# Eleven slots at the ends of a pipeline: one half of a small product in each beat, and a second buffer for the transposed input

## The chip, the cores and the metric

The kernel runs on one core of a Trainium2 chip. The metric is the device time of one launch in microseconds (us). Before the change the median of three runs is 1562.19 us (1560.45 to 1562.98).

## The reference

For each of 16 sequences `x` of shape (512, 128), with weights that are shared by all of them:

```
xn  = layernorm(x)
q, k, v = xn Wq + bq, xn Wk + bk, xn Wv + bv            # 16 heads of 8
ctx = softmax(q k^T * SCALE) v                           # "own" attention, 512 x 512 per head
output = ctx Wo + bo
rq  = output Wrq + brq
rctx[p] = softmax(rq rk[p]^T * SCALE) rv[p]              # "past" attention, p = 0, 1, 256 keys each
recursive = mean over p of rctx[p]
gate = sigmoid([output, recursive] Wg + bg)
s   = output * (1 - gate) + recursive * gate
g   = silu( (silu(xn wg^T) * (xn wu^T)) wd^T )           # the second branch, hidden size 384
out = x + s * g
```

`rk` and `rv` come from the past states and are the same for all sequences.

## The kernel before

**Stages and beats.** The work is 32 stages, two for each sequence: its own attention and its past attention. A stage has 64 tiles of 128 x 512 scores (16 heads, four row blocks each), and 16 *beats* of four tiles. Each tile is scored twice. First TensorE writes it into one of three PSUM banks `MX` (L770) and VectorE takes the row maxima (L957); GpSimd splits those maxima into three bf16 parts, TensorE transposes them and SyncE copies them into spare lanes of the stacked queries (`stack_q`, `stack_rq`). Then TensorE scores the tile again with the maxima subtracted, into one of three banks `SC` (L792), ScalarE takes the exponential (L855, `probs`), and TensorE multiplies with the values (L809, bank `CT`). ScalarE copies `CT` out to `U` twice in an own stage and four times in a past stage.

**Slots.** A `Slot` (L119) is 16 beats in which one stage is exponentiated and the maxima of a later stage are taken, four beats behind (`maxima_of`, L129: in beats 0 to 3 the last four of the stage that is exponentiated in this slot, then the first twelve of the next). `first_slots` (L190) writes seven slots by hand, `odd_slot` and `even_slot` (L151, L164) give the steady pairs, and `last_slots` (L239) has the end. I name a slot by the stage that it exponentiates: stage 0 is sequence 0 own, 1 is sequence 1 own, 2 sequence 2 own, 3 past of 0, 4 past of 1; steady slots are 5 to 25; then 26 (past of 12), 27 (own of 14), 28 (own of 15), 29 to 31 (past of 13, 14, 15).

**Small products.** All other matrix products go through one PSUM bank, `Z`: the transposed input (`xnT`), q, k, v, `o` (the output projection), `rq`, `gate`, the second branch (three `ffn gate`, three `ffn up`, one `ffn y` per sequence) and the transposes of the maxima (`max own`, `max past`, two halves each). The field `small` of a slot says which stand behind which beat on TensorE. Since there is one bank, TensorE's next small product waits until the one before was emptied (`free_Z`, L651): by ScalarE for most, by ScalarE's tanh and then VectorE for `ffn gate` and `ffn y`, by VectorE for `ffn up`. Products with an entry in `COLUMN_PARTS` (L140) are done in two halves of 256 columns. In the steady slots the table gives each half its own beat; in the hand-written slots `numbered` and `in_parts` put both halves into the same beat.

**The order on the other engines.** ScalarE takes a beat's small products behind its four exponentials. VectorE takes those of a beat in the next beat, behind the first or second maximum. GpSimd works through `pool` (layer norm, splits of q, k, rq into bf16 parts, `norm own`, `norm past`, `mix`, `gated`), SyncE's DMA queue through `sync`, both strictly in the listed order. `inverses` names the beat at whose end VectorE inverts the softmax sums of the stage before (`invert`, L1008). Those sums come by a chain on SyncE's queue: "keep own 1" stores `U` to memory (L593), "sums own" waits until it landed and loads the rows with the sums (L602), VectorE inverts them (L1010), "turn own" stores and reloads them spread over partitions (L618, L624), and GpSimd multiplies (`norm own`, L1180) into `ctxT`, which `o` reads.

**Stacks.** "stack q", "stack k" and "stack rq" issue eight DMAs each (L525) out of the split parts into `stack_q`, `stack_k` (two buffers each, by the parity of the sequence). They wait until the scores of two sequences before are done.

Of the kernel before, what the change touches and what calls it, by code (L numbers as in the profile page):

```python
# [5 lines left out]
F32 = mybir.dt.float32  # L6
# [7 lines left out]
S = 512  # L14
H = 128
# [161 lines left out]
def numbered(*tasks):  # L177

    return {b: in_parts(name, i) for i, beats in tasks for b, name in beats.items()}
# [10 lines left out]
def first_slots():  # L190
# [13 lines left out]
             numbered((0, {5: "max own 1"}),  # L204
                      (1, {**ffn(0, 1, 2, 3, 4, 6), 7: "ffn y", 13: "max own 0"}),
                      (2, {8: "xnT", 9: "q", 11: "k", **ffn(12, 14, 15)})),
             listed(("max own 1", 0), ("split q", 2), ("max own 0", 1), ("split k", 2)),
             listed(("load x", 3), ("max own 1", 0), ("store g", 1), ("keep own 0", 0), ("max own 0", 1), ("stack q", 2),
                    ("stack k", 2))),
        Slot(("own", 1), ("own", 2),  # L210
             numbered((0, {7: "o", 10: "rq"}), (1, {5: "max own 1"}),
                      (2, {0: "ffn up 1", 2: "ffn gate 2", 3: "ffn up 2", 4: "ffn y", 8: "v", 13: "max own 0"})),
             listed(("max own 1", 1), ("norm own", 0), ("xn", 3), ("max own 0", 2), ("split rq", 0)),
             listed(("keep own 1", 0), ("sums own", 0), ("turn own", 0), ("max own 1", 1), ("store g", 2), ("keep own 0", 1),
                    ("load x", 4), ("max own 0", 2), ("stack rq", 0)), {3: ("own", 0)}),
        Slot(("own", 2), ("past", 0),
             numbered((0, {13: "max past 0"}), (1, {7: "o", 10: "rq"}),
                      (2, {5: "max own 1"}), (3, {2: "xnT", 3: "q", 4: "k", 11: "v", **ffn(12, 14)})),
             listed(("max own 1", 2), ("split q", 3), ("norm own", 1), ("split k", 3), ("max past 0", 0), ("split rq", 1)),
             listed(("keep own 1", 1), ("sums own", 1), ("turn own", 1), ("max own 1", 2), ("stack q", 3), ("stack k", 3),  # L220
                    ("keep own 0", 2), ("max past 0", 0), ("stack rq", 1)), {3: ("own", 1)}),
        Slot(("past", 0), ("past", 1),
             numbered((2, {7: "o", 11: "rq"}), (0, {5: "max past 1"}),
                      (3, {2: "ffn gate 1", 3: "ffn up 1", 9: "ffn gate 2", 10: "ffn up 2"}), (1, {13: "max past 0"})),
# [14 lines left out]
def last_slots():  # L239
# [4 lines left out]
             numbered((L - 3, {5: "max past 1"}), (L - 2, {11: "o", 14: "rq"}),  # L244
                      (L - 1, {1: "v", 2: "ffn gate 2", 3: "ffn up 2", 13: "max own 0"}),
                      (L, {4: "xnT", 7: "q", 8: "k", 9: "v"})) | {0: [("ffn up 3", L - 1)]},
# [3 lines left out]
                    ("stack q", L), ("stack k", L), ("turn past 0", L - 3), ("keep past 2", L - 3), ("max own 0", L - 1)),  # L250
             {3: ("own", L - 2), 11: ("past 0", L - 3)}),
        Slot(("own", L - 1), ("own", L),
             numbered((L - 3, {12: "gate"}), (L - 1, {5: "max own 1", 2: "ffn y"}),
                      (L, {**ffn(3, 4, 6, 8, 11, 14), 13: "max own 0"})),
             listed(("split rq", L - 2), ("max own 1", L - 1), ("norm past", L - 3), ("mix", L - 3), ("max own 0", L),
                    ("gated", L - 3)),
             listed(("keep past 3", L - 3), ("sums past 1", L - 3), ("stack rq", L - 2), ("turn past 1", L - 3),
                    ("store g", L - 1), ("max own 1", L - 1), ("keep own 0", L - 1), ("max own 0", L)), {3: ("past 1", L - 3)}),
        Slot(("own", L), ("past", L - 2),
             numbered((L - 1, {8: "o", 11: "rq"}), (L, {5: "max own 1", 7: "ffn y"}), (L - 2, {13: "max past 0"})),  # L260
             listed(("max own 1", L), ("norm own", L - 1), ("max past 0", L - 2), ("split rq", L - 1)),
             listed(("keep own 1", L - 1), ("sums own", L - 1), ("store out", L - 3), ("turn own", L - 1), ("max own 1", L),
                    ("store g", L), ("keep own 0", L), ("max past 0", L - 2), ("stack rq", L - 1), ("load late", L - 2)),
             {3: ("own", L - 1)}),
        Slot(("past", L - 2), ("past", L - 1),
             numbered((L, {8: "o", 11: "rq"}), (L - 1, {13: "max past 0"}), (L - 2, {5: "max past 1"})),
# [3 lines left out]
                    ("max past 0", L - 1), ("stack rq", L)), {3: ("own", L), 11: ("past 0", L - 2)}),  # L270
        Slot(("past", L - 1), ("past", L),
             numbered((L - 2, {11: "gate"}), (L, {13: "max past 0"}), (L - 1, {5: "max past 1"})),
# [6 lines left out]
             numbered((L - 1, {11: "gate"}),  # L279
                      (L, {5: "max past 1", 9: "ctx past 0", 10: "ctx past 1", 14: "ctx past 2"})),  # L280
# [11 lines left out]
def all_slots():  # L292
    steady = []
    for n in range(FIRST_PAIR, BATCH - 3):
        steady += [odd_slot(n), even_slot(n)]
    return first_slots() + steady + last_slots()


def build(nc, x, xT, past, weights, columns, rows, w_gate, w_up, w_down, out):
    with ExitStack() as ctx:  # L300
# [29 lines left out]
        xnT = sb("xnT", [128, S], F32)  # L330
# [33 lines left out]
        ctxT = sb("ctxT", [128, S], F32)  # L364
# [149 lines left out]
        def _(sp):  # L514
# [32 lines left out]
            def task(name, i):  # L547
# [65 lines left out]
                elif name.startswith("turn"):  # L613
# [5 lines left out]
                    if i > 0:  # L619
                        sp.wait_ge(ctxT_made if which == "own" else out_made, i)  # L620
# [29 lines left out]
        def _(pe):  # L650
# [16 lines left out]
            def small_task(name, i, before):  # L667
# [572 lines left out]
```

## Time and profile before

| | |
|---|---|
| Median of three runs | 1562.19 us (1560.45 to 1562.98) |
| The profiled execution's own time | 1561.2 us |
| Its span | 1559.4 us |
| TensorE busy | 1463.8 us (94%) |
| VectorE busy | 1381.7 us (89%) |
| ScalarE busy | 1258.3 us (81%) |
| GpSimd busy | 622.3 us (40%) |

The profile's page gives busy time per engine, the chain of work that ended last, and groups of instructions. The view of stretches gives the same busy times for windows that one chooses, with the granted clock of TensorE as a share of full speed (1.00 is 2.4 GHz, 0.50 is 1.2 GHz); restricted to one tile it counts that tile's instructions alone. With windows that run from one slot's first exponential to the next's, it is a table of slot lengths. The timeline gives the instructions of an engine in order of time, with the idle time before one and what ended it.

### The profile page before, as it was taken

To read this page: it belongs to the slowest core of one execution; us is meant where nothing else is said; L and a number is where in the kernel's file an instruction comes from. 1 tells how busy PE (TensorE), PEld (TensorE's weight loads), DVE (VectorE), ACT (ScalarE), POOL (GpSimd) and SP (SyncE) were. 2 spreads that over 40 slices of the span, in tenths; PEclk is the share of its full clock that TensorE was granted. 3 is DMA by queue.
4 is the path that set the end of the run, shared out by engine and by line. 5 is a ranking of instruction groups with operands and counts; after the bars stand their busy time and mean duration, and the time that the engine had idled before them with its cause. 6 is when DMAs were issued, how large, how long until landed. Compare 5 with 4: busy or idle time off the path is not lost.

```text
span 1559.4 us, 28125 instructions
## 1 busy us (share of the span) xinstructions
PE 1463.8 (94%) x9680; PEld 445.6 (29%) x9680; DVE 1381.7 (89%) x2368; ACT 1258.3 (81%) x2585; POOL 622.3 (40%) x896
## 2 busy tenths in 40 slices
PE   7998999899999999999999999999999998988886
PEld 6532222222222222222222222222222222322222
DVE  6888998899999999999999999999999997889972
ACT  3377888888888888888888888888888887778886
POOL 4522414344533544453354445335444543202222
PEclk9999999999999999999999999999999999999999
DMA  6304342242433434243343424334342434113320
GB/s 133 76 17 97 75 109 67 74 98 68 106 87 86 92 84 102 67 106 87 86 92 84 102 67 107 87 86 92 85 101 67 107 87 104 44 45 81 82 73 29
DMA packets 128588, 130.09 MB, mean 83 GB/s; under 512 B 37056, under 2 KB 96576, under 8 KB 128448
## 3 DMA queue, kind: packets, MB, share of 16 engines
q1 hardware_dynamic: 128448, 128.31, 34.0%
q8 instruction: 78, 1.28, 0.3%
q14 instruction: 62, 0.51, 0.1%
HBM read 39.72 MB, written 34.01 MB: 47 GB/s over the span
## 4 chain that ended last, share of the span: by engine, by line
PE 69%; DVE 22%; ACT 4%; issue 3%; SPq 2%; DMA 1%; ACTq 0%; POOL 0%; DVEq 0%; POOLq 0%
PE CT L809 27%; PE MX L770 24%; DVE top_past L957 10%; DVE top_own L957 8%; PE Z L750 3%; ACT probs L855 3%; PE Z L745 2%; PE Z L747 2%; SPq L525 2%; DVE hT L1000 1%; PE Z L742 1%; PE Z L736 1%; PE Z L738 1%; PE Z L725 1%; PE Z L722 1%
## 5 line engine op out<-in xcount | busy, mean ns | idle before, releaser
L855 ACT ACTIVATE probs<-SC 128x512 f32<-128x512 f32 x2024 | 1093.5, 604 | 188.7 <-PE SC L792 184.9
L957 DVE TENSOR_REDUCE top_own<-MX 128x1 f32<-128x512 f32 x1000 | 626.4, 682 | 80.9 <-PE MX L770 77.0
L957 DVE TENSOR_REDUCE top_past<-MX 128x2 f32<-128x512 f32 x1024 | 639.9, 683 | 47.7 <-PE MX L770 35.9
L770 PE MATMUL MX<-stack_k,stack_q 64*128 64x512 bf16 x1000 | 311.6, 384 | 29.7 <-DVE top_own L957 24.4
L792 PE MATMUL SC<-stack_q,stack_k 64*128 64x512 bf16 x1024 | 319.8, 383 | 4.0 <-DMA stack_q<-topT_own 3.7
L770 PE MATMUL MX<-stack_rk,stack_rq 64*128 64x512 bf16 x960 | 296.0, 382 | 18.3 <-DVE top_past L957 16.7
L792 PE MATMUL SC<-stack_rq,stack_rk 64*128 64x512 bf16 x960 | 300.8, 382 | 0.2
L809 PE MATMUL CT<-probs,past_values 128*32 128x512 f32 x2048 | 273.6, 606 | 9.4 <-ACT probs L855 5.6
L809 PE MATMUL CT<-probs,values 128*32 128x512 f32 x2048 | 273.4, 606 | 1.6
L770 PEld LDWEIGHTS MX<-stack_k,stack_q 64*128 64x128 bf16 x1000 | 63.1, 94 | 328.0 <-DVE top_own L957 289.8
L1106 POOL CAST top_parts_own<-top_own 128x32 bf16<-128x32 f32 x32 | 6.8, 211 | 360.0 <-DVE top_own L957 360.0
L770 PEld LDWEIGHTS MX<-stack_rk,stack_rq 64*128 64x128 bf16 x960 | 60.6, 93 | 311.3 <-DVE top_past L957 265.9
L1106 POOL CAST top_parts_past<-top_past 128x64 bf16<-128x64 f32 x32 | 7.6, 238 | 275.2 <-DVE top_past L957 275.2
L915 ACT ACTIVATE tanh_f<-Z 128x256 f32<-128x256 f32 x128 | 47.1, 386 | 50.2 <-PE Z L750 25.5
L866 ACT ACTIVATE U<-CT 128x512 f32<-128x512 f32 x96 | 57.5, 599 | 15.0 <-PE CT L809 9.1
L792 PEld LDWEIGHTS SC<-stack_q,stack_k 64*128 64x128 bf16 x1024 | 65.5, 94 | 11.0 <-ACT probs L855 4.4
L809 PEld LDWEIGHTS CT<-probs,past_values 128*32 128x32 f32 x2048 | 40.3, 108 | 98.8 <-ACT probs L855 76.3
L809 PEld LDWEIGHTS CT<-probs,values 128*32 128x32 f32 x2048 | 40.3, 108 | 96.5 <-ACT probs L855 66.0
L747 PE MATMUL Z<-xnT,wffn 128*128 128x256 f32 x192 | 61.9, 418 | 5.0 <-DVE tanh_f L996 3.7
L792 PEld LDWEIGHTS SC<-stack_rq,stack_rk 64*128 64x128 bf16 x960 | 63.0, 93 | 7.8 <-ACT probs L855 5.3
L745 PE MATMUL Z<-xnT,wffn 128*128 128x256 f32 x192 | 62.5, 421 | 1.8 <-DVE hT L1000 0.6
L499 POOL TENSOR_TENSOR inv_past<-tanh_g,inv_past 128x512 f32<-128x512 f32 x15 | 19.1, 1277 | 101.0 <-ACT tanh_g L912 101.0
(148 smaller groups left out, 1421.2 us busy)
## 6 DMA issues: line engine op xcount, KB each, us to landing
u_d<-U SPq DMA_DIRECT2D x92, 256.0 KB, 3.2
stack_q<-parts_q SPq DMA_DIRECT2D x128, 128.0 KB, 3.2
stack_k<-parts_k SPq DMA_DIRECT2D x128, 128.0 KB, 3.3
stack_rq<-parts_rq SPq DMA_DIRECT2D x120, 128.0 KB, 3.3
ctx_past<-u_d SPq DMA_DIRECT2D x60, 128.0 KB
inv_past<-inv_d SPq DMA_DIRECT2D x60, 128.0 KB
x_in<-x SPq DMA_DIRECT2D x16, 256.0 KB, 3.9
g_d<-g_new SPq DMA_DIRECT2D x16, 256.0 KB, 3.7
```

Of the source, the lines that this page charges most:

```text
L499: ops.tensor_tensor(diff, tanh_g[:], diff, ALU.mult).then_inc(gated_steps, 1)
L525: sp.dma_start(dst[:, pos, :], src[2 * D * pos:2 * D * (pos + 1)].rearrange("p l s -> p (l s)")).then_inc(raised[g], 16)
L745: last = nc.tensor.matmul(Zc, wffn[:, 0, n // 2 * 128:(n // 2 + 1) * 128], xnT[:, columns], start=True, stop=True)
L747: last = nc.tensor.matmul(Zc, wffn[:, 1, n // 2 * 128:(n // 2 + 1) * 128], xnT[:, columns], start=True, stop=True)
L750: last = nc.tensor.matmul(Zc, wffn[:, 2, b * 128:(b + 1) * 128], hT[:, b, columns], start=(b == 0), stop=(b == NB - 1))
L770: nc.tensor.matmul((MX[BANK[n]] if wide is None else (MX + SC)[wide])[:], qs[rows, pos, st * 128:(st + 1) * 128], ks[rows, pos, :], start= ...
L792: nc.tensor.matmul((SC[BANK[n]] if wide is None else all_banks[wide])[:], ks[rows, pos, st * 128:(st + 1) * 128], qs[rows, pos, :], start= ...
L809: last = nc.tensor.matmul(CT[32 * u:32 * u + 32, :], vals[:, st, (FIRST_HEAD if kind == "own" else PAST_HEAD)[group] + u, :], probs[:, bea ...
L855: nc.scalar.activation(probs[:, beat % PBUF, u, :], (SC[BANK[n]] if wide is None else all_banks[wide])[:], ACT.Exp, scale=SCALE).then_inc( ...
L866: nc.scalar.activation(U[:, n % 2, :], CT[:], ACT.Copy).then_inc(U_filled[kind], 1)
L915: nc.scalar.activation(tanh_f[:, columns], Zc, ACT.Tanh, scale=2.0 if kind == "ffn y" else 0.5).then_inc(tanh_done[kind], 1)
L957: nc.vector.tensor_reduce(top[kind][:, half, :, u % 2, c, st], (MX[BANK[n]] if maxima_bank(s, n) is None else (MX + SC)[maxima_bank(s, n)] ...
```

## The change

In the slots of stages 0 to 4 and 26 to 31 the table of small products is written anew: each half stands in a beat of its own, and no beat has two. The second branch, which stood in a few beats, is spread: that of sequence 1 now runs through the slots of stages 0 and 1, that of 2 through 1 to 3, that of 3 through 3 and 4, that of 14 and 15 through 26 to 29. The halves move between slots with that. The number of small steps, a full product counted as two and with it the two halves of the maxima:

| slot of stage | 0 | 1 | 2 | 3 | 4 | 26 | 27 | 28 | 29 | 30 | 31 |
|---|---|---|---|---|---|---|---|---|---|---|---|
| before | 27 | 16 | 17 | 14 | 6 | 20 | 18 | 8 | 6 | 4 | 6 |
| after | 16 | 16 | 16 | 16 | 16 | 16 | 16 | 12 | 8 | 4 | 6 |

A steady pair of slots has 16 and 15.

Two changes of buffers go with it. `xnT`, the transposed input, gets a second buffer, since the second branch of one sequence is still running when the next input is transposed; ScalarE's copy into it waits for the second branch and the `v` of two sequences before. For the room, `ctxT` becomes the same memory as `inv_own`; so the reload of `inv_own` in "turn own" waits for `o` of the sequence before and no longer for `ctxT`.

On SyncE's queue "store g" (the store of the second branch) moves: of sequence 1 from the slot of stage 0 to that of stage 2, of sequence 2 from stage 1 to stage 4, of sequence 3 from stage 4 to the first steady slot, of sequence 15 from stage 28 to 29. In the slot of stage 26 "stack k" moves behind "max own 0". On GpSimd's list of stage 0 "split k" and "max own 0" change places. The steady slots are otherwise as before.

```
         Slot(("own", 0), ("own", 1),
-             numbered((0, {5: "max own 1"}),
-                      (1, {**ffn(0, 1, 2, 3, 4, 6), 7: "ffn y", 13: "max own 0"}),
-                      (2, {8: "xnT", 9: "q", 11: "k", **ffn(12, 14, 15)})),
+             {0: [("ffn gate 0", 1)], 1: [("ffn gate 1", 1)], 2: [("ffn up 0", 1)], 3: [("xnT", 2)], 4: [("q 0", 2)],
+              5: [("max own 1", 0)], 6: [("q 1", 2)], 7: [("k 0", 2)], 8: [("k 1", 2)], 9: [("ffn up 1", 1)],
+              10: [("ffn gate 2", 1)], 11: [("ffn gate 3", 1)], 12: [("ffn up 2", 1)], 13: [("max own 0", 1)],
+              14: [("ffn up 3", 1)], 15: [("ffn gate 4", 1)]},
...
-        xnT = sb("xnT", [128, S], F32)
+        xnT = [sb(f"xnT{p}", [128, S], F32) for p in range(2)]
...
-        ctxT = sb("ctxT", [128, S], F32)
+        ctxT = inv_own
...
-                        sp.wait_ge(ctxT_made if which == "own" else out_made, i)
+                        sp.wait_ge(*((filled["o"], 2 * i) if which == "own" else (out_made, i)))
...
-                    nc.scalar.activation(xnT[:], Z[:], ACT.Copy).then_inc(emptied[kind], 1)
+                    if i > 1:
+                        act.wait_ge(filled["ffn up"], 2 * NB * (i - 1))
+                        act.wait_ge(filled["v"], 2 * i - 2)
+                    nc.scalar.activation(xnT[i % 2][:], Z[:], ACT.Copy).then_inc(emptied[kind], 1)
...
+    steady[0].sync.insert(3, ("store g", FIRST_PAIR))
```

**VectorE in the slot of stage 1, up to the inversion.** TENSOR_REDUCE are maxima, the rows that write `tanh_f`, `hT` and `g_new` are VectorE's share of `ffn gate`, `ffn up` and `ffn y`, RECIPROCAL is the inversion of the sums of sequence 0. Before:

```order
L1000 TENSOR_TENSOR hT<-tanh_f,Z 128x256 x2
L957 TENSOR_REDUCE top_own<-MX 128x1 x9
L996 SCALAR_TENSOR_TENSOR tanh_f<-tanh_f,Z 128x256 x2
L957 TENSOR_REDUCE top_own<-MX 128x1 x2
L1010 RECIPROCAL sums_own<-sums_own 128x64
L957 TENSOR_REDUCE top_own<-MX 128x1
L1000 TENSOR_TENSOR hT<-tanh_f,Z 128x256 x2
L957 TENSOR_REDUCE top_own<-MX 128x1 x5
L1005 SCALAR_TENSOR_TENSOR g_new<-tanh_f,Z 128x256 x2
```

After:

```order
L1013 SCALAR_TENSOR_TENSOR tanh_f<-tanh_f,Z 128x256
L974 TENSOR_REDUCE top_own<-MX 128x1 x3
L1017 TENSOR_TENSOR hT<-tanh_f,Z 128x256
L974 TENSOR_REDUCE top_own<-MX 128x1 x4
L1017 TENSOR_TENSOR hT<-tanh_f,Z 128x256
L974 TENSOR_REDUCE top_own<-MX 128x1 x3
L1027 RECIPROCAL sums_own<-sums_own 128x64
L974 TENSOR_REDUCE top_own<-MX 128x1 x14
L1022 SCALAR_TENSOR_TENSOR g_new<-tanh_f,Z 128x256
```

The pairs (`x2`) became single halves, and behind the inversion the next one comes later; the inversion itself stands behind the same maximum, the sixteenth of the slot.

**SyncE's queue from the slot of stage 0 into that of stage 1.** `u_d<-U` is "keep own", `sums_own<-u_d` what the inversion waits for. Before:

```order
L573 DMA g_d<-g_new 128x512 [waits emptied_ffn_y]
L593 DMA u_d<-U 128x512 [waits U_filled_own]
L544 DMA stack_q<-topT_own 8x16x128 [waits emptied_max_own]
L525 DMA stack_q<-parts_q 128x1x512 [waits scored,split_steps_q]
L525 DMA stack_q<-parts_q 128x1x512 x7
L525 DMA stack_k<-parts_k 128x1x512 [waits scored,split_steps_k]
L525 DMA stack_k<-parts_k 128x1x512 x7
L593 DMA u_d<-U 128x512 [waits U_filled_own]
L602 DMA sums_own<-u_d 128x1x64 [waits U_kept_1,U_kept_0]
```

After:

```order
L607 DMA u_d<-U 128x512 [waits U_filled_own]
L558 DMA stack_q<-topT_own 8x16x128 [waits emptied_max_own]
L539 DMA stack_q<-parts_q 128x1x512 [waits scored,split_steps_q]
L539 DMA stack_q<-parts_q 128x1x512 x7
L539 DMA stack_k<-parts_k 128x1x512 [waits scored,split_steps_k]
L539 DMA stack_k<-parts_k 128x1x512 x7
L607 DMA u_d<-U 128x512 [waits U_filled_own]
L616 DMA sums_own<-u_d 128x1x64 [waits U_kept_1,U_kept_0]
```

Only the store of `g` has left; the sixteen stack DMAs, which wait for the last score of stage 0, still stand ahead of the sums.

**SyncE's queue in the slot of stage 26.** `stack_q<-topT_own` brings the first half of the maxima of stage 27. Before:

```order
L525 DMA stack_q<-parts_q 128x1x512 [waits scored,split_steps_q]
L525 DMA stack_q<-parts_q 128x1x512 x7
L525 DMA stack_k<-parts_k 128x1x512 [waits scored,split_steps_k]
L525 DMA stack_k<-parts_k 128x1x512 x7
L618 DMA inv_d<-sums_past 128x64 [waits inverted_past_0]
L628 DMA inv_past<-inv_d 64x1x512 [waits inverses_kept_past_0,out_made]
L628 DMA inv_past<-inv_d 64x1x512
L593 DMA u_d<-U 128x512 [waits U_filled_past]
L544 DMA stack_q<-topT_own 8x16x128 [waits emptied_max_own]
```

After:

```order
L539 DMA stack_q<-parts_q 128x1x512 [waits scored,split_steps_q]
L539 DMA stack_q<-parts_q 128x1x512 x7
L632 DMA inv_d<-sums_past 128x64 [waits inverted_past_0]
L642 DMA inv_past<-inv_d 64x1x512 [waits inverses_kept_past_0,out_made]
L642 DMA inv_past<-inv_d 64x1x512
L607 DMA u_d<-U 128x512 [waits U_filled_past]
L558 DMA stack_q<-topT_own 8x16x128 [waits emptied_max_own]
L539 DMA stack_k<-parts_k 128x1x512 [waits scored,split_steps_k]
L539 DMA stack_k<-parts_k 128x1x512 x7
```

The eight DMAs of "stack k" went from ahead of the maxima to behind them.

## Rows read from the trace of the kernel before

**Rows 1.** The page: busy us (share of the span) xinstructions, of two engines.
```profile
PE 1463.8 (94%) x9680; PEld 445.6 (29%) x9680; DVE 1381.7 (89%) x2368; ACT 1258.3 (81%) x2585; POOL 622.3 (40%) x896
```

**Rows 2.** Stretches, instructions of tile probs alone: window, length, busy (count), clock, DMA.
```profile
65.10:117.00 51.90, 16.11 (x124) 2.49 (x128) 34.71 (x65) 1.00 0.20 46
117.00:169.00 52.00, 16.92 (x128) 2.39 (x124) 34.33 (x65) 1.00 0.35 79
169.00:215.70 46.70, 17.05 (x128) 2.52 (x128) 34.38 (x65) 1.00 0.49 99
215.70:263.30 47.60, 17.05 (x128) 2.52 (x128) 34.11 (x66) 1.00 0.27 74
263.30:310.30 47.00, 17.05 (x128) 2.52 (x128) 33.63 (x65) 1.00 0.32 84
...
946.70:991.80 45.10, 17.04 (x128) 2.52 (x128) 34.95 (x66) 1.00 0.44 96
991.80:1037.60 45.80, 17.05 (x128) 2.52 (x128) 34.61 (x64) 1.00 0.30 83
...
1264.50:1315.50 51.00, 17.05 (x128) 2.52 (x128) 34.56 (x64) 0.99 0.42 103
1315.50:1368.90 53.40, 18.55 (x128) 2.60 (x128) 34.45 (x65) 0.95 0.19 48
1368.90:1415.30 46.40, 17.04 (x128) 2.52 (x128) 33.65 (x64) 1.00 0.17 46
1415.30:1459.30 44.00, 17.05 (x128) 2.52 (x128) 33.60 (x65) 1.00 0.35 91
```

**Rows 3.** The same view, single beats: two ffn-gate halves; y; gate; xnT; two empty.
```profile
964.89:970.34 5.45, 2.13 (x16) 0.32 (x16) 4.36 (x8) 1.00 0.78 142
1008.65:1012.17 3.52, 1.06 (x8) 0.16 (x8) 2.19 (x4) 1.00 0.10 23
978.59:981.86 3.27, 1.06 (x8) 0.16 (x8) 2.16 (x4) 1.00 0.88 169
946.65:949.95 3.30, 1.36 (x12) 0.32 (x16) 2.25 (x5) 1.00 0.88 203
1417.94:1423.28 5.34, 2.13 (x16) 0.32 (x16) 3.90 (x8) 1.00 0.71 194
```

**Rows 4.** Timeline, SyncE's queue (stage 1): start, length, instructions [idle before <-who].
```profile
115.45 5.77 SPq L525 DMA_DIRECT2D stack_q<-parts_q  x8
...
127.51 0.83 SPq L593 DMA_DIRECT2D u_d<-U  x1
131.13 0.52 SPq L602 DMA_DIRECT2D sums_own<-u_d  x1
```

**Rows 5.** Timeline, VectorE's inversions in the slots of stage 1 and stage 2.
```profile
133.25 0.55 DVE L1010 RECIPROCAL sums_own<-sums_own 128x64 f32<-128x64 f32 x1 [3.25 <-DMA sums_own<-u_d]
...
180.28 0.54 DVE L1010 RECIPROCAL sums_own<-sums_own 128x64 f32<-128x64 f32 x1
```

**Rows 6.** Timeline, TensorE's two longest waits: in stage 1, ahead of stage 27.
```profile
134.40 0.39 PE L770 MATMUL MX<-stack_k,stack_q 64*128 64x512 bf16 x1 [2.50 <-DVE top_own L957]
...
1314.89 0.61 PE L792 MATMUL SC<-stack_q,stack_k 64*128 64x512 bf16 x1 [3.68 <-DMA stack_q<-topT_own]
```

**Rows 7.** Waits, whole run: engine line <- waited for: us in total, times, longest us.
```profile
PE SC L792 <- DMA stack_q<-topT_own: 3.7, 1, 3.7
```

**Rows 8.** Stretches around the second of them: all instructions; then probs alone.
```profile
1311.20:1314.10 2.90, 0.01 (x1) 0.00 (x0) 1.50 (x3) 0.73 (x2) 2.67 (x4) 1.00 0.51 185
1314.10:1321.00 6.90, 6.11 (x27) 0.92 (x27) 3.17 (x5) 3.69 (x7) 0.89 (x1) 0.51 0.12 44
...
1315.53:1322.70 7.17, 3.63 (x16) 0.40 (x16) 4.12 (x8) 0.62 0.15 46
```

**Rows 9.** Timeline, SyncE's queue ahead of stage 27, and in the slot of stage 4.
```profile
1311.70 0.63 SPq L544 DMA_DIRECT2D stack_q<-topT_own  x1
...
272.90 0.52 SPq L602 DMA_DIRECT2D sums_past<-u_d  x1
```

More of the change, by code:

```diff
@@ L210, in first_slots @@
+             listed(("max own 1", 0), ("split q", 2), ("split k", 2), ("max own 0", 1)),
+             listed(("load x", 3), ("max own 1", 0), ("keep own 0", 0), ("max own 0", 1), ("stack q", 2), ("stack k", 2))),
         Slot(("own", 1), ("own", 2),
-             numbered((0, {7: "o", 10: "rq"}), (1, {5: "max own 1"}),
-                      (2, {0: "ffn up 1", 2: "ffn gate 2", 3: "ffn up 2", 4: "ffn y", 8: "v", 13: "max own 0"})),
[4 rows of a table added]
              listed(("max own 1", 1), ("norm own", 0), ("xn", 3), ("max own 0", 2), ("split rq", 0)),
-             listed(("keep own 1", 0), ("sums own", 0), ("turn own", 0), ("max own 1", 1), ("store g", 2), ("keep own 0", 1),
+             listed(("keep own 1", 0), ("sums own", 0), ("turn own", 0), ("max own 1", 1), ("keep own 0", 1),
@@ L215, in first_slots @@
                     ("load x", 4), ("max own 0", 2), ("stack rq", 0)), {3: ("own", 0)}),
         Slot(("own", 2), ("past", 0),
-             numbered((0, {13: "max past 0"}), (1, {7: "o", 10: "rq"}),
-                      (2, {5: "max own 1"}), (3, {2: "xnT", 3: "q", 4: "k", 11: "v", **ffn(12, 14)})),
[3 rows of a table added]
              listed(("max own 1", 2), ("split q", 3), ("norm own", 1), ("split k", 3), ("max past 0", 0), ("split rq", 1)),
-             listed(("keep own 1", 1), ("sums own", 1), ("turn own", 1), ("max own 1", 2), ("stack q", 3), ("stack k", 3),
-                    ("keep own 0", 2), ("max past 0", 0), ("stack rq", 1)), {3: ("own", 1)}),
+             listed(("store g", 1), ("keep own 1", 1), ("sums own", 1), ("turn own", 1), ("max own 1", 2), ("stack q", 3),
+                    ("stack k", 3), ("keep own 0", 2), ("max past 0", 0), ("stack rq", 1)), {3: ("own", 1)}),
@@ L255, in last_slots @@
              listed(("split rq", L - 2), ("max own 1", L - 1), ("norm past", L - 3), ("mix", L - 3), ("max own 0", L),
                     ("gated", L - 3)),
[L257 to L258 removed]
+             listed(("keep past 3", L - 3), ("sums past 1", L - 3), ("stack rq", L - 2), ("turn past 1", L - 3), ("max own 1", L - 1),
+                    ("store g", L - 1), ("keep own 0", L - 1), ("max own 0", L)), {3: ("past 1", L - 3)}),
@@ L262, in last_slots @@
              listed(("keep own 1", L - 1), ("sums own", L - 1), ("store out", L - 3), ("turn own", L - 1), ("max own 1", L),
-                    ("store g", L), ("keep own 0", L), ("max past 0", L - 2), ("stack rq", L - 1), ("load late", L - 2)),
+                    ("keep own 0", L), ("max past 0", L - 2), ("stack rq", L - 1), ("load late", L - 2)),
              {3: ("own", L - 1)}),
         Slot(("past", L - 2), ("past", L - 1),
-             numbered((L, {8: "o", 11: "rq"}), (L - 1, {13: "max past 0"}), (L - 2, {5: "max past 1"})),
+             {1: [("ffn y 0", L)], 3: [("ffn y 1", L)], 5: [("max past 1", L - 2)], 7: [("o 0", L)], 8: [("o 1", L)],
+              10: [("rq 0", L)], 11: [("rq 1", L)], 13: [("max past 0", L - 1)]},
```

50 lines of the change are left out of this document (26 added, 24 removed), and 10 rows, old and new, of the table sync.

## The prediction

> **What bounds the kernel now.** I read the page's busy times first. TensorE is at 94% and VectorE at 89% of the span [rows 1]; but both are averages, and what matters is how long a slot takes. So next I cut the run at the first exponential of each slot [rows 2] (64 exponentials lie in each window; a 65th or 66th overlaps its edge). The steady pair takes 45.1 and 45.8 us with 16 and 15 small steps. The first five slots take 51.9, 52.0, 46.7, 47.6 and 47.0, together 245.2 against some 227 for five steady ones; those of stages 26 to 28 take 51.0, 53.4 and 46.4; the one of stage 29, with few small steps, 44.0. The reader is to see two things there: about 32 us stand above the steady pace in the slots that the change rewrites, and an almost empty slot is hardly faster than a full steady one. A beat is held by the loop of the maxima (TensorE fills one of three banks, VectorE empties it), and one half of a product fits beside that loop; a second one in the same beat does not.
>
> **The price of a beat.** Windows from one beat's first exponential to the next's give it [rows 3]: two beats with a half of `ffn gate` each take 5.45 us (2.73 each), a half of `ffn y` 3.52, a half of `gate` 3.27, `xnT` 3.30, two empty beats 5.34 (2.67 each). The remaining kinds follow from whole slots [rows 2]: the odd slot has `xnT`, two halves of `gate` and 13 others, (45.10 - 3.30 - 6.54) / 13 = 2.71; the even one two halves of `ffn y`, an empty beat and 13 others, (45.80 - 7.04 - 2.67) / 13 = 2.78. I take 2.75 for every ordinary half or maxima step. A slot of 16 steps then costs 44.0, plus 0.55 for `xnT`, 0.77 for each half of `ffn y`, 0.52 for each half of `gate`.
>
> **The change, slot by slot (new - old).** The instructions are the same before and after; only their beats change, so the sum is one of slots.
> - Stage 0: 16 steps with `xnT`: 44.55 - 51.9 = -7.3. It loses 11 steps, which go to slots with room.
> - Stage 1: 44.0 + 1.54 = 45.5 without waits. But it has a wait that the change does not touch. SyncE can issue sixteen stack DMAs only when stage 0 is scored, from 115.45 on; "keep own 1" comes 12.06 later, at 127.51, and the sums are loaded at 131.13 [rows 4]. VectorE inverts at 133.25, 16.25 after the slot's first exponential (117.0), and waited 3.25 for it [rows 5], so it was there after 13.0. In the slot of stage 2, whose first four beats are lighter, the inversion comes 180.28 - 169.0 = 11.3 after the start [rows 5], and the new slot of stage 1 has one half in each of them. The queue is as slow as before, so VectorE now waits 16.25 - 11.3 = 5.0. What gets earlier ahead of the inversion is given back in front of it. VectorE's maxima stand behind the inversion, TensorE waits for those, and ScalarE for TensorE.
> - That longer wait has a second price. TensorE stood still for 2.50 in this place [rows 6] and the granted clock stayed at 1.00; it would now stand for 2.50 + (5.0 - 3.25) = 4.25. Ahead of stage 27 it stood for 3.68 [rows 6], and there the clock fell to half (1.2 GHz) for the next 6.9 us; two beats without a small step took 7.17 in that stretch [rows 8] in place of 5.34 [rows 3], 1.83 more. Since 4.25 lies beyond the gap where it fell, I count 1.8. Stage 1 together: 45.5 + 5.0 + 1.8 - 52.0 = +0.3. If the clock stays up it is -1.5.
> - Stage 2: with `xnT` 44.55 - 46.7 = -2.15. Stage 3: with two halves of `ffn y` 45.5 - 47.6 = -2.1.
> - Stage 4: two halves of `ffn y` and two of `gate`, 44.0 + 1.54 + 1.04 = 46.6. It goes from 6 steps to 16 and gains nothing for that, since its full `ffn y` and `gate` are split. The sums here are loaded at 272.90 [rows 9] and land some 2.1 later (131.13 to 133.25), 11.7 after the slot's start at 263.3; VectorE comes after 11.3, so 0.4 of waiting: 47.0 - 47.0 = 0. The store of `g` that is put ahead of that load is issued while the queue waits for "keep" to land anyway; uncovered it would cost one issue, 0.5 (the load's own length).
> - Stage 26: with `xnT` 44.55 - 51.0 = -6.45. The old slot ends with TensorE waiting 3.68 for the maxima of stage 27 [rows 6], the only wait of that kind in the run [rows 7]. Their DMA was issued at 1311.70 [rows 9], behind eight DMAs of "stack k". Eight such issues take 5.8 [rows 4]. With them behind it, the maxima go out when they are ready, behind beat 13 at some 39, land 3.2 later (1311.70 to 1314.89) at 42.5, and are due at 43.0 (TensorE scores a stage's last tile and turns to the next some 1.55 ahead of its first exponential, 115.45 to 117.0). This is tight. What speaks for it is that the steady odd slots have their maxima behind the same beat 13, with two DMAs, and wait for none [rows 7].
> - Stage 27: two halves each of `ffn y` and `gate`, 46.6 - 53.4 = -6.8; in it are the 1.8 of the low clock, which goes with its wait.
> - Stage 28: 12 steps; not under the 44.0 of stage 29: 44.0 - 46.4 = -2.4. Stage 29: two halves of `ffn y` in beats that were empty, 2 x (3.52 - 2.67) = +1.7. Stages 30 and 31 keep their steps: 0.
>
> Sum: -7.3 + 0.3 - 2.15 - 2.1 + 0 = -11.25 at the start, -6.45 - 6.8 - 2.4 + 1.7 = -13.95 at the end, -25.2 in all. The profiled execution took 1561.2; 1561.2 - 25.2 = 1536.0. The median of the runs lies 1.0 above it, so **1537.0**.
>
> The edits of buffers I cost at nothing. The new waits in front of the copy of `xnT` are for products of two sequences before, and those stand at least a slot earlier in the table; bounds: 0 below, and above the issue of a wait, under 0.1 in each of 14 copies. The reload of `inv_own` waits for an `o` that stands a slot earlier too. The in-place multiply on GpSimd has the same size as before.
>
> On the price of the low clock, the trace's row and a page differ. The Trainium skill, page "TensorE: Matmul & The Clock Gate", section "HAM oscillation", reckons the cold penalty as the throttled time times (1 - 1.2/2.4). By that a stretch of 6.9 us would cost 3.4 in the slot of stage 1 and the forecast would be 1538.6 (the stretch that goes is inside the old time of stage 27, whatever it cost there). By the row it is 1.8; in an ordinary beat TensorE waits for a part of the time anyway, so I take the row.
>
> **The rivals.**
> 1. *The wait in stage 1 does not grow.* If the queue got through its sixteen stack DMAs faster, or the sums were there at 11.3, stage 1 would be 45.5: 7 less, **1530**. The queue's times speak against it: nothing ahead of the sums has changed but a store of `g`, issued long before.
> 2. *The maxima of stage 27 still come late.* My margin there is half a microsecond. If TensorE waits as before, 3.7 and 1.8 for the clock come back: **1542.5**. Anything in between is possible, since a wait of a microsecond or two would leave the clock up.
> 3. *The hand-over of `Z` becomes the bound.* With a step in every beat, each waits for the one before through ScalarE and VectorE. Some 115 halves get a beat of their own in these slots; if each cost 0.25 more than 2.75, that is 29, and the kernel is slower than before: **1566**. From 3.0 a beat on this decides. Against it: the steady slots hand over in every beat, at 2.71 to 2.78, and the same kinds follow each other there.
> 4. *The change only moves steps.* The number of steps is the same, and where a full product was followed by an empty beat, splitting it gives nothing. Then only stages 0, 26 and 27 gain, where full products were packed: -7.3 - 6.45 - 6.8 + 0.3 + 1.7 = -18.6, **1543.5**.
>
> **How the numbers follow.** Forecast (each slot within 1 us of its sum, so some 6 in all: 1531 to 1543) 0.70; rival 1 0.08; rival 2 0.08; rival 4 0.07; rival 3 0.04; and 0.03 for a partial hand-over cost around 1555. The range reaches to rivals 1, 2 and 4: **1530 to 1546**. About 0.2% (3 us) is what a measurement can tell here. Faster by more 0.93, within 0.03, slower 0.04.
>
> **What would show it.** Cut by slots, stages 0, 26 and 27 at 44 to 47, and stage 1 still at 51 to 53 with an inversion that waits 5 us and a stretch at half clock behind it; no low clock ahead of stage 27; stage 29 longer by 1.7. If stage 1 is at 46, the step on the queue is wrong; if the ordinary beats of stages 0 to 4 are at 3.0, the price of a half is.

## The result

The changed kernel takes 1534.78 us (median, 1533.65 to 1536.03) against 1561.93 for the kernel before beside it: a ratio of 0.9827, 95% interval 0.981 to 0.9844, or 27 us. The forecast of 1537.0 lies 2.2 above it, inside the range and with the right sign. The profiled execution took 1534.09, with a span of 1532.3.

The page's busy times after the change (us, share of the span, instructions), which answer to [rows 1]:

```profile
PE 1464.3 (96%) x9680; PEld 435.1 (28%) x9680; DVE 1377.2 (90%) x2368; ACT 1258.0 (82%) x2585; POOL 621.1 (41%) x896
```

The instructions are the same in number and the busy times agree within 5 us on every engine but PEld (10 less). So 27 us of waiting have left the span, not 27 us of work. The cuts at the first exponential of each slot, instructions of tile probs alone, answer to [rows 2] (window, length, busy and count of TensorE, weight loads and ScalarE, clock, DMA share, GB/s):

```profile
64.20:107.90 43.70, 15.98 (x120) 2.36 (x120) 34.81 (x64) 1.00 0.22 47
107.90:162.00 54.10, 17.91 (x128) 2.56 (x128) 35.11 (x65) 0.94 0.35 73
162.00:206.00 44.00, 17.04 (x128) 2.51 (x128) 35.00 (x64) 1.00 0.50 105
206.00:252.30 46.30, 17.05 (x128) 2.52 (x128) 35.00 (x64) 1.00 0.29 79
252.30:299.50 47.20, 17.05 (x128) 2.51 (x128) 34.94 (x64) 1.00 0.31 84
...
1162.80:1208.70 45.90, 17.05 (x128) 2.52 (x128) 34.70 (x65) 1.00 0.31 83
1208.70:1253.70 45.00, 17.04 (x128) 2.52 (x128) 34.91 (x65) 1.00 0.44 96
1253.70:1298.70 45.00, 17.10 (x132) 2.58 (x136) 34.91 (x65) 1.00 0.41 104
1298.70:1345.30 46.60, 16.99 (x128) 2.46 (x128) 34.91 (x64) 1.00 0.29 67
1345.30:1389.30 44.00, 17.05 (x128) 2.52 (x128) 34.56 (x65) 1.00 0.15 42
1389.30:1434.00 44.70, 17.05 (x128) 2.52 (x128) 33.94 (x65) 1.00 0.34 94
```

The rows are the slots of stages 0 to 4, a steady pair, and stages 26 to 29. One slot stands out: stage 1, at 54.1 and a clock of 0.94. All others are between 43.7 and 47.2, against 44.0 to 53.4 in [rows 2]. New minus old:

| slot of stage | 0 | 1 | 2 | 3 | 4 | 26 | 27 | 28 | 29 | 30, 31 |
|---|---|---|---|---|---|---|---|---|---|---|
| said | -7.3 | +0.3 | -2.15 | -2.1 | 0 | -6.45 | -6.8 | -2.4 | +1.7 | 0 |
| measured | -8.2 | +2.1 | -2.7 | -1.3 | +0.2 | -6.0 | -6.8 | -2.4 | +0.7 | -1.1 |

The sums are -25.2 said and -25.5 measured (start -11.25 and -9.9, end -13.95 and -15.6). Not foreseen were 0.9 less ahead of the first exponential (64.2 against 65.1) and 0.7 less behind the last. The 21 slots between, 310.3 to 1264.5 before and 299.5 to 1253.7 after, take 954.2 in both.

What is left in stage 1 shows in the timeline (start, length, engine, line, instruction; in brackets the idle time ahead of it and what ended it). SyncE's queue, VectorE's inversion and TensorE's matmul of the maxima, the counterparts of [rows 4 to 6]:

```profile
106.95 6.08 SPq L539 DMA_DIRECT2D stack_q<-parts_q  x8
...
113.14 5.98 SPq L539 DMA_DIRECT2D stack_k<-parts_k  x8
...
119.52 0.49 SPq L607 DMA_DIRECT2D u_d<-U  x1
...
123.21 0.55 SPq L616 DMA_DIRECT2D sums_own<-u_d  x1
...
125.35 0.55 DVE L1027 RECIPROCAL sums_own<-sums_own 128x64 f32<-128x64 f32 x1 [6.02 <-DMA sums_own<-u_d]
...
126.51 0.60 PE L784 MATMUL MX<-stack_k,stack_q 64*128 64x512 bf16 x1 [5.79 <-DVE top_own L974]
```

Read from top to bottom, this is one chain: SyncE spends 12.57 on sixteen issues (106.95 to 119.52), then issues "keep own 1" (3.69 to the load of the sums), then that load (2.14 to the inversion). VectorE has stood for 6.02 and TensorE for 5.79. The chain of work that ended last, in order of time, runs through the same instructions:

```profile
119.52 3.62 DMA u_d<-U
...
123.21 2.12 DMA sums_own<-u_d
...
125.82 0.64 DVE top_own L974
...
126.51 0.60 PE MX L784
```

And behind that wait the clock is at half, as it was in [rows 8] (all instructions; PE, PEld, DVE, ACT, POOL, then the clock):

```profile
124.50:131.40 6.90, 4.89 (x20) 1.50 (x22) 4.17 (x7) 2.13 (x5) 0.67 (x1) 0.51 0.32 86
```

In the slot of stage 26 SyncE's queue now sends the maxima of stage 27 ahead of "stack k", 39.9 us after the slot's start; TensorE's wait of [rows 7] has no counterpart in the waits of the changed kernel. Its first score of stage 27, which reads them, starts 4.5 after that issue with no idle time in front:

```profile
1293.57 0.64 SPq L558 DMA_DIRECT2D stack_q<-topT_own  x1
1294.31 5.75 SPq L539 DMA_DIRECT2D stack_k<-parts_k  x8
...
1298.11 0.39 PE L806 MATMUL SC<-stack_q,stack_k 64*128 64x512 bf16 x1
```

In the slot of stage 27 the change also puts "store g" of sequence 14 behind "max own 1", which the list of moves above leaves out. In neither kernel do the waits show TensorE waiting for that DMA of the maxima.

### The profile page after: what moved, and what is told of

It is laid out like the page before. It is cut to its first block, busy times and chain, and to the rows that moved or that the text cites. A ratio compares the mean times of both kernels' runs of the same rounds, so it can differ in the third digit from the quotient of the medians.

```text
span 1532.3 us, 28192 instructions
## 1 busy us (share of the span) xinstructions
PE 1464.3 (96%) x9680; PEld 435.1 (28%) x9680; DVE 1377.2 (90%) x2368; ACT 1258.0 (82%) x2585; POOL 621.1 (41%) x896
## 4 chain that ended last, share of the span: by engine, by line
PE 72%; DVE 21%; ACT 3%; issue 2%; POOL 1%; SPq 1%; DMA 1%; ACTq 0%; POOLq 0%; DVEq 0%
PE CT L823 28%; PE MX L784 26%; DVE top_past L974 10%; DVE top_own L974 8%; PE Z L764 3%; PE Z L759 2%; ACT probs L869 2%; PE Z L761 1%; PE Z L750 1%; PE Z L756 1%; PE Z L752 1%; PE Z L736 1%; PE Z L739 1%; DVE hT L1017 1%; PE SC L806 1%
## 5 line engine op out<-in xcount | busy, mean ns | idle before, releaser
L761 PE MATMUL Z<-xnT,wffn 128*128 128x256 f32 x192 | 65.3, 424 | 4.0 <-DVE tanh_f L1013 2.2
L759 PE MATMUL Z<-xnT,wffn 128*128 128x256 f32 x192 | 65.6, 426 | 2.5 <-DVE hT L1017 0.6
```

The costliest lines, as they stand in the source:

```text
L759: last = nc.tensor.matmul(Zc, wffn[:, 0, n // 2 * 128:(n // 2 + 1) * 128], xnT[i % 2][:, columns], start=True, stop=True)
L761: last = nc.tensor.matmul(Zc, wffn[:, 1, n // 2 * 128:(n // 2 + 1) * 128], xnT[i % 2][:, columns], start=True, stop=True)
```

## The experiments

The theory: a second half in one beat costs time that an empty beat does not give back (so spreading is what gains at both ends); in the slot of stage 26 the place of "stack k" decides; and stage 1 is held by SyncE's queue ahead of the sums, with the low clock as its consequence. The rivals are those of the prediction, each put to a kernel that undoes or moves one thing. Differences to the changed kernel are taken between the two ratios to the kernel before, since the kernels ran on different chips: 0.001 is 1.6 us.

### The two ends apart

`first_only` takes the new table for stages 0 to 4 alone, `last_only` for 26 to 31 alone; the buffers stay as the change has them.

```diff
-        Slot(("past", L - 3), ("own", L - 1),
-             {0: [("ffn up 3", L - 1)], 1: [("ffn gate 4", L - 1)], 2: [("ffn gate 5", L - 1)], 3: [("v 0", L - 1)], 4: [("xnT", L)],
...
+        Slot(("past", L - 3), ("own", L - 1),
+             numbered((L - 3, {5: "max past 1"}), (L - 2, {11: "o", 14: "rq"}),
...
```

> The new table in the slots of stages 0 to 4 alone; those of stages 26 to 31 as before. Theory (the sum goes slot by slot): the start alone gains some 11 us, 1551. Rival (the tables only shift waits that come back at the other end): nothing like 11; under 5 or over 18.

> The new table in the slots of stages 26 to 31 alone, with both buffers; those of stages 0 to 4 as before. Theory: the end alone gains some 14 to 16 us, 1546 to 1548, and the two parts add up to the whole. Rival: they do not add up.

Measured: `first_only` 1550.36, ratio 0.9919 (0.9903 to 0.9936), 12.7 less than before; `last_only` 1548.18, 0.9902 (0.9888 to 0.9917), 15.3 less. Together that is 28.0 against the 27.0 of the whole change, so within these intervals the ends add up and neither leans on the other. The end gained what was said. The start's 12.7 is not all its own: in the profile of `first_only` its five slots gain 9.8 (11.25 said), 1.1 lies ahead of the first exponential, and 1.0 in the slot of stage 27, which has its old table and there a stretch at half clock of 3.4 us in place of 6.9.

One row was not expected. In `last_only` the slot of stage 1, under the table of before, took 54.4 rather than the 52.0 of [rows 2] (probs alone, then VectorE's inversion):

```profile
116.40:170.80 54.40, 16.88 (x128) 2.36 (x120) 34.33 (x65) 0.97 0.35 76
...
133.46 0.55 DVE L1019 RECIPROCAL sums_own<-sums_own 128x64 f32<-128x64 f32 x1 [4.09 <-DMA sums_own<-u_d]
```

Its wait was 4.09 in place of the 3.25 of [rows 5], since the eight issues of "stack k" took 6.92 in place of 6.14 and the sums came as much later. TensorE stood for 3.34 in place of 2.50, and the clock fell. With the same table this slot can come out either way; the row of before on which I rested the term was one sample of two.

### Halves put back in pairs

`pairs` puts 40 neighbouring halves of a product back into one beat, and leaves the beat in front empty. The steps themselves, the queues and the buffers stay.

```diff
+def in_pairs(small):
+    beats = sorted(small)
+    for a, b in zip(beats, beats[1:]):
...
+        if i == j and kind in COLUMN_PARTS and int(n) % 2 == 0 and other == f"{kind} {int(n) + 1}":
+            small[b] = small.pop(a) + small[b]
...
-    return first_slots() + steady + last_slots()
+    first, last = first_slots(), last_slots()
+    for slot in first[2:] + last[1:-1]:
+        slot.small = in_pairs(slot.small)
+    return first + steady + last
```

> Slots as in the changed kernel, with the same steps in each and in the same order, but 40 neighbouring pairs of halves are put back into one beat each, with an empty beat in front. Theory (a second half in a beat does not fit beside the loop of the maxima): each pair costs 0.3 to 0.9 us more, some 38 of them count (two lie ahead of the wait in stage 1): 12 to 20 us longer than the changed kernel. Rival (only the number of steps in a slot counts, the split of a product nothing): under 3 us longer.

Measured: 1549.52, ratio 0.9909 (0.9895 to 0.9924), 12.8 more than the changed kernel. Every rewritten slot grew, by 13.4 together; the slots of stages 3, 4, 27 and 29:

```profile
208.90:256.80 47.90, 17.20 (x132) 2.67 (x136) 34.45 (x65) 1.00 0.27 76
256.80:306.30 49.50, 17.05 (x132) 2.52 (x129) 34.33 (x65) 1.00 0.29 82
...
1307.00:1355.70 48.70, 17.19 (x132) 2.66 (x136) 34.46 (x65) 1.00 0.26 63
...
1400.70:1447.10 46.40, 17.05 (x128) 2.52 (x128) 33.73 (x65) 1.00 0.34 91
```

They are 1.6, 2.3, 2.1 and 1.7 longer than with halves apart. That is 13.4 / 40 = 0.34 a pair: an empty beat gives back most of what a full one beside it takes, but not all. Rival 4 is out as a whole: spreading alone is worth about half of the gain. Rival 3 is out too, since halves apart are cheaper, not dearer.

### "stack k" in the slot of stage 26

`stack_k_back` has the old place of "stack k" in that one slot, and is otherwise the changed kernel.

```diff
-                    ("stack q", L), ("turn past 0", L - 3), ("keep past 2", L - 3), ("max own 0", L - 1), ("stack k", L)),
+                    ("stack q", L), ("stack k", L), ("turn past 0", L - 3), ("keep past 2", L - 3), ("max own 0", L - 1)),
```

> The changed kernel with stack k of sequence 15 put back ahead of the maxima of stage 27 on SyncE's queue. Theory: the maxima's DMA goes out some 6 us later, TensorE waits 3 to 5 us ahead of stage 27, the clock falls to half there, 5 to 7 us longer in all. Rival (the maxima are late for another reason, or the queue has room by now): within 1 us.

Measured: 1541.61, ratio 0.9861 (0.9846 to 0.9876), 5.3 more than the changed kernel. SyncE's issue of the maxima, TensorE's wait for it, and the slots of stages 26 and 27:

```profile
1299.75 0.64 SPq L558 DMA_DIRECT2D stack_q<-topT_own  x1
...
1302.77 0.39 PE L806 MATMUL SC<-stack_q,stack_k 64*128 64x512 bf16 x1 [3.79 <-DMA stack_q<-topT_own]
...
1254.30:1303.20 48.90, 17.05 (x128) 2.51 (x128) 34.86 (x65) 1.00 0.42 107
1303.20:1351.50 48.30, 17.80 (x128) 2.52 (x128) 34.98 (x64) 0.96 0.20 53
```

The maxima go out 45.4 after the slot's start instead of 39.9, TensorE waits 3.79, and the two slots are 48.9 and 48.3 instead of 45.0 and 46.6: 5.6 together. This is the wait of [rows 6] again, under the new table. So five of the 12.8 us that stages 26 and 27 gained are one line of the queue, not the spreading. If the parts add, some 9 of the 27 us are left beside this line and the 12.8 of `pairs`: that would be the halves moved out of full slots into others, which no run undid by itself.

### Stage 1: four ways at one wait

`keep_first` puts "stack k" of sequence 2 behind "keep own 1", ahead of "sums own".

```diff
-             listed(("load x", 3), ("max own 1", 0), ("keep own 0", 0), ("max own 0", 1), ("stack q", 2), ("stack k", 2))),
+             listed(("load x", 3), ("max own 1", 0), ("keep own 0", 0), ("max own 0", 1), ("stack q", 2))),
...
-             listed(("keep own 1", 0), ("sums own", 0), ("turn own", 0), ("max own 1", 1), ("keep own 0", 1),
+             listed(("keep own 1", 0), ("stack k", 2), ("sums own", 0), ("turn own", 0), ("max own 1", 1), ("keep own 0", 1),
```

> On SyncE's queue the eight DMAs of stack k of sequence 2 go from ahead of keep own 1 of sequence 0 to between it and the load of the sums; nothing else. Theory (the queue's order is what VectorE waits for in stage 1): the store lands while stack k is issued, the inversion starts some 4 us earlier, VectorE waits about 2 us in place of 6, the clock stays up; 5 to 6 us faster than the changed kernel. Rival (the wait is for the DMA engines, which move the same 16 stacks either way): the inversion moves by under 1 us and the time with it.

Measured: 1531.83, ratio 0.98 (0.9784 to 0.9816), 4.2 less than the changed kernel, with intervals that just overlap. SyncE's queue, the inversion, TensorE's matmul behind it, the slot of stage 1 (probs alone) and the stretch after the wait (all instructions):

```profile
113.59 0.86 SPq L607 DMA_DIRECT2D u_d<-U  x1
114.55 6.25 SPq L539 DMA_DIRECT2D stack_k<-parts_k  x8
...
120.92 0.52 SPq L616 DMA_DIRECT2D sums_own<-u_d  x1
...
124.08 0.55 DVE L1027 RECIPROCAL sums_own<-sums_own 128x64 f32<-128x64 f32 x1 [3.99 <-DMA sums_own<-u_d]
...
125.23 0.39 PE L784 MATMUL MX<-stack_k,stack_q 64*128 64x512 bf16 x1 [3.75 <-DVE top_own L974]
...
108.70:160.10 51.40, 17.92 (x128) 2.55 (x128) 35.08 (x65) 0.97 0.36 77
...
125.86:129.28 3.42, 3.42 (x16) 0.70 (x15) 2.39 (x4) 1.95 (x5) 0.00 (x0) 0.50 0.25 77
```

Half of this was a miss. The order of the queue counts, since the inversion comes 15.4 after the slot's start instead of 17.45, and the slot is 2.7 shorter (51.4 against 54.1). But the wait is 3.99 and not the 2 I expected, and TensorE's 3.75 still dropped the clock, for 3.4 us. The load of the sums took 3.16 (120.92 to 124.08) where it had taken 2.14. What differs is that it follows at once on eight DMAs of 128 KB each, so I tried it with four of them in front.

`sums_between` issues groups 0 and 1 of "stack k" ahead of the sums, groups 2 and 3 behind.

```diff
-             listed(("keep own 1", 0), ("sums own", 0), ("turn own", 0), ("max own 1", 1), ("keep own 0", 1),
+             listed(("keep own 1", 0), ("stack k front", 2), ("sums own", 0), ("stack k back", 2), ("turn own", 0), ("max own 1", 1), ("keep own 0", 1),
...
+                elif name in ("stack k front", "stack k back"):
+                    stack_task("k", i, stack_k[p], "own", range(2) if name.endswith("front") else range(2, GROUPS))
```

> As keep_first, but only the first half of stack k stands ahead of the sums, the second half behind. Theory: no wait at the inversion, the slot of stage 1 at 45.5 to 46.5, 7.5 to 8.5 us faster than the changed kernel. Rival: TensorE waits for the late stacks instead, no faster than keep_first.

Measured: 1527.67, ratio 0.9776 (0.9761 to 0.979), 8.0 less than the changed kernel; its interval lies clear of that one's. The same rows:

```profile
113.78 0.66 SPq L609 DMA_DIRECT2D u_d<-U  x1
114.54 2.89 SPq L539 DMA_DIRECT2D stack_k<-parts_k  x4
...
117.64 0.69 SPq L618 DMA_DIRECT2D sums_own<-u_d  x1
...
119.47 3.29 SPq L539 DMA_DIRECT2D stack_k<-parts_k  x4
...
120.16 0.55 DVE L1029 RECIPROCAL sums_own<-sums_own 128x64 f32<-128x64 f32 x1
...
108.70:154.60 45.90, 17.04 (x128) 2.52 (x128) 35.00 (x64) 1.00 0.40 86
```

The inversion stands 11.5 after the slot's start with no idle time in front, the clock stays at 1.00 and the slot takes 45.9: 8.2 less, which is the whole gain of the run. "keep own 1" needs some four us to land; four issues of "stack k" fill that time and eight overrun it. Rival 1 of the prediction gave stage 1 without its wait as 45.5. The sums were there in time here only because of this edit, but its price was right within 0.4.

`invert_5` leaves the queue alone and lets VectorE invert behind beat 5 instead of beat 3.

```diff
-                    ("load x", 4), ("max own 0", 2), ("stack rq", 0)), {3: ("own", 0)}),
+                    ("load x", 4), ("max own 0", 2), ("stack rq", 0)), {5: ("own", 0)}),
```

> The changed kernel with VectorE's inversion of sequence 0 behind beat 5 in place of beat 3; the queue is as it was. Theory: VectorE waits some 1 us in place of 6 and the clock stays up, but the product o behind beat 7 needs what comes 6 to 7 us after the inversion, so TensorE waits some 2 us there; 4 to 6 us faster. Rival (the same chain ends in o anyway, and the wait only changes its place): under 2 us faster.

Measured: 1529.06, ratio 0.9782 (0.9767 to 0.9797), 7.0 less than the changed kernel. The inversion, TensorE's first matmul of `o`, and the slot:

```profile
125.72 0.55 DVE L1027 RECIPROCAL sums_own<-sums_own 128x64 f32<-128x64 f32 x1 [0.88 <-DMA sums_own<-u_d]
...
132.33 0.70 PE L750 MATMUL Z<-inv_own,W 128*128 128x256 f32 x2 [1.50 <-POOL inv_own L1197]
...
108.00:156.40 48.40, 17.05 (x128) 2.52 (x128) 35.15 (x65) 1.00 0.38 82
```

The sums still arrive as late as before, but the wait shrinks to 0.88 since two more beats of maxima go ahead of it. That is more than the 4 to 6 expected: the wait and the clock both went. A new wait of 1.50 appears at `o`, which needs the inverted sums.

`invert_5_o_8` also moves `o` one beat back, behind the second half of `ffn y`.

```diff
-              5: [("max own 1", 1)], 6: [("ffn y 0", 1)], 7: [("o 0", 0)], 8: [("o 1", 0)], 9: [("ffn y 1", 1)],
+              5: [("max own 1", 1)], 6: [("ffn y 0", 1)], 7: [("ffn y 1", 1)], 8: [("o 0", 0)], 9: [("o 1", 0)],
```

> As invert_5, and in the slot of stage 1 the second half of ffn y goes ahead of o: ffn y 1 in beat 7, o 0 and o 1 in beats 8 and 9. Theory (in invert_5 TensorE waited 1.5 us in beat 7 for what o reads, and that and its followers are the 2.4 us by which its slot is longer than the one of sums_between): the slot of stage 1 at 46 to 47 us with 0.9 of waiting at the inversion, 1.5 to 2.5 us faster than invert_5, some 9 faster than the changed kernel. Rival (two halves of ffn y in beats 6 and 7 cost what the wait cost): within 0.5 us of invert_5.

Measured: 1528.77, ratio 0.9784 (0.9768 to 0.98), no different from `invert_5`: in total the rival's number, and not the 1.5 to 2.5 less that were expected. The slot did what was expected (probs alone):

```profile
108.20:154.80 46.60, 17.05 (x128) 2.52 (x128) 35.15 (x65) 1.00 0.40 85
```

It is 1.8 shorter, but of that only 0.7 shows in the spans (1526.4 against 1527.1), and the stretch behind the last exponential is 0.7 longer (16.1 against 15.4), with the clock falling about 3 us earlier there. Whether the one causes the other stays open: among the kernels with the new table at the end, that stretch varies by 1.4 us. A difference of 1 us in total can't be told by these runs.

### What the low clock costs

`busy` keeps the wait of stage 1 and gives TensorE 20 matmuls, whose results are not used, into a free bank while it lasts.

```diff
+                            if E == ("own", 1) and b == 4 and j == 2:
+                                pe.wait_ge(emptied["v"], 5)
+                                for _ in range(20):
+                                    nc.tensor.matmul(Z[:, 0:128], ident[:], ident[:], start=True, stop=True)
```

> The changed kernel with 20 matmuls without a use on TensorE at the place where it waits in stage 1 (they write the free bank Z), to keep it from standing still. Theory (the low clock behind the wait costs time of its own): the granted clock stays at 1.00 there, VectorE waits 6 us as before, and the run is 1.5 to 2.5 us faster. By the Trainium skill's reckoning of the cold penalty (page TensorE: Matmul & The Clock Gate, section HAM oscillation), 3.4. Rival (the loop has room, the low clock costs nothing): within 0.5 us.

Measured: 1533.41, ratio 0.9807 (0.9793 to 0.9822), 3 us less by the ratios, but with intervals that overlap, so the total alone decides nothing. The stretches do. First those of `busy`, by probs alone: the slot of stage 1 and the two beats round the wait; then VectorE's inversion:

```profile
108.50:160.80 52.30, 17.04 (x128) 2.52 (x128) 35.13 (x65) 1.00 0.36 76
119.96:131.54 11.58, 2.09 (x17) 0.28 (x17) 4.48 (x9) 1.00 0.42 104
...
126.28 0.55 DVE L1031 RECIPROCAL sums_own<-sums_own 128x64 f32<-128x64 f32 x1 [6.37 <-DMA sums_own<-u_d]
```

and the same two beats of the changed kernel:

```profile
119.31:132.70 13.39, 3.00 (x16) 0.36 (x16) 4.46 (x8) 0.75 0.34 87
```

The clock stays at 1.00 although VectorE waits 0.35 longer than in the changed kernel (6.37 against 6.02), and the slot is 1.8 shorter (52.3 against 54.1). So the low clock costs 13.39 - (11.58 - 0.35) = 2.2 there. The slot without a wait, `sums_between`, gives the same: 54.1 - 45.9 - 6.02 = 2.2. In `keep_first`, with 3.4 us at half clock, it is 51.4 - 45.9 - 3.99 = 1.5.

The Trainium skill ("TensorE: Matmul & The Clock Gate", "HAM oscillation") reckons the cold penalty as the throttled time times (1 - 1.2/2.4), which is 3.4 for this stretch of 6.9. The measurement decides: 2.2. The first 2.0 of the 6.9 (124.50 to 126.51) lie inside TensorE's wait, where it has no work to lose. By the same reckoning the 4.9 of its work would cost an estimated 2.4, and the 3.4 of `keep_first`, which are all work, 1.7.

## Why the prediction held, and where it missed

- **The price of a beat and the sums of slots: right.** Stages 0, 2, 3, 4 and 26 to 28 came out within 0.9 of their sums. Stage 4 did so by other terms: its 0.4 of waiting did not come (VectorE inverted at 263.61, 11.3 after the slot's start, with no idle time in front), but the two halves of `ffn y` in its last beats took 3.82 and 3.65 where I took 3.52. `pairs` shows the mechanism: with the same steps in the same slots, two halves in a beat and none in the next cost 0.34 more than one in each. Solved for the ordinary halves as in the prediction, the slots of 16 steps give 2.7 to 2.8, against the 2.75 read from the steady ones.
- **Stage 1: right in mechanism, mis-sized.** "VectorE now waits 16.25 - 11.3 = 5.0" measured 6.02. VectorE was there 11.4 after the slot's start, as said; the inversion came at 17.45 and not 16.25. Of that, 0.6 is the term "115.45 to 117.0": the last score now stands 0.95 and not 1.55 ahead of the slot's first exponential, since beat 15 of stage 0 has one half of `ffn gate` behind that score where it had two (0.70 of TensorE for 1.13, and 0.39 of ScalarE for 0.66). Another 0.5 is the sixteen issues (12.57, said 12.06). I had measured the lateness from an event, the first exponential, that the change itself moves against the one that starts the queue.
- **The clock behind that wait: right, price low.** TensorE stood 5.79 (said 4.25), the clock fell for 6.9, and it cost 2.2 by `busy` where I took 1.8. My row began with the slot, at 1315.53 [rows 8]; TensorE was at work under the low clock from 1314.89 on [rows 6], and that part I left out. The wait (+1.0) and the clock (+0.4) leave 0.4 of the 1.8 by which stage 1 missed. That is the slot itself: without a wait it takes 45.9 in `sums_between`, and I had 45.5.
- **Stage 26: right, with more room than the half microsecond I gave it.** Nothing waits there. The maxima went out at 39.9 (said "some 39") and were due at 44.4 (said 43.0), since TensorE turned to stage 27 only 0.6 and not 1.55 ahead of its first exponential. Where TensorE did wait for this DMA it came 3.2 [rows 6, 9] and 3.0 (`stack_k_back`) after the issue, so I estimate 1.3 to 1.5 of room in the 4.5 of here. `stack_k_back` brings the old wait back at 3.79 (3.68 in [rows 6]) and costs 5.3 where rival 2 says 5.5.
- **Stage 29: +1.7 was too much, +0.7 came.** Two terms were off. I priced a half of `ffn y` in an empty beat as 3.52 - 2.67 = 0.85 each. The beats with it do take some 3.66, but the empty one behind each is shorter, 2.50 and 2.66, where the empty beats there took 3.09 and 2.75 before. The first five beats grew by 1.44 (probs alone, before and after):

```profile
1415.32:1429.11 13.79, 5.33 (x40) 0.79 (x40) 10.42 (x22) 1.00 0.53 131
...
1389.28:1404.51 15.23, 5.33 (x40) 0.79 (x40) 10.52 (x22) 1.00 0.49 123
```

The other eleven beats shrank by 0.7, from 30.2 to 29.5. There `o` and `rq` were full products in one beat each, and their halves now stand apart. I had this splitting in my sum at nothing, as in the slots of stages 30 and 31, where only the halves of `gate` came apart and 0.5 and 0.6 were gained. `pairs` puts the pair of stage 30 back into one beat, and that slot is at 44.5 again (44.6 before, 44.1 after).
- **Buffers at nothing: borne out.** The steady slots take 954.2 us with either kernel's buffers. Taking the second buffer away by itself was not tried, because the new table reads `xnT` over more slots than one buffer serves.
- **The total is nearer than the terms.** Stage 1 came 1.8 too long; stage 29 and the last two slots (-1.0 and -1.1) and the two ends of the run (-0.9, -0.7) made up for it. The stretch ahead of the first exponential was not in my sum at all. The 1.6 of the two ends are luck: ahead of the first exponential all eleven kernels have the same table and still range from 64.0 to 65.1, and behind the last one the kernels with the new end differ by up to 1.4.

## What to carry to other kernels

Where a loop has one handover a beat, price an edit by whole slots cut at the same event, and put one small product into each beat before packing two into one: it was worth 0.34 us a pair here, some 13 us in all. When such spreading makes an engine earlier, look at what it waits for next. In stage 1 what the spreading saved was lost to a small load behind sixteen issues. There the order of one queue (four issues between the store and that load, not eight, and not sixteen ahead of the store) gave 8 us, and inverting two beats later in the table gave 7. Measure how late a load is from the event that starts its queue, not from one that the change moves.

## What was new about the hardware

- **A small load behind large ones.** The sums' load took 2.14 where nothing stood right ahead of it on the queue, and 3.16 right behind eight DMAs of 128 KB in `keep_first`; behind four, in `sums_between`, it landed 2.5 after its issue, just as VectorE came to it. Issuing takes its share too: sixteen of them kept SyncE for 12.1 to 12.6 us, some 0.75 to 0.8 each, so a queue's order is time on the path. In the first 1.58 us of that load in `keep_first` the 16 DMA engines were 93% busy; in the changed kernel they moved nothing in its first 1.29. So the load met the stacks' data there, but which of the shared resources it waited for the trace doesn't show. The Trainium skill ("DMA: Bandwidth & Descriptors", "Latency and other measured facts") gives HBM access as 0.2 us on average and 2 at high load. The 1.0 us more that `keep_first` shows is less than the difference of the two, and no run here separates that latency from queueing in the DMA engines.
- **The clock after a wait.** TensorE's waits of 3.34 (`last_only`), 3.68, 3.75, 3.79 and 5.79 us each had a stretch at half clock (1.2 GHz) behind them, some 6.9 or 3.4 us long; in the changed kernel it began 2.0 before the wait was over. The wait of 2.50 [rows 6] had none. The longer wait did not always have the longer stretch: 6.9 with 3.68, and 3.4 with 3.75. Filling the longest with unused matmuls kept the clock up. Two runs of the same table in stage 1 (3.25 and 4.09 of VectorE's waiting) came out on either side, 2.4 us apart, of which 0.84 is the longer wait itself.
